# Single tiles among the whole tiles of a mixture of experts, and straight programs for its loops

### Which function is being tuned?

```python
xn = _layernorm(x, axis=-1)
s = _L0_attn_ref(xn, ...)                 # linear attention
g = _silu(_L0_ffn_ref(xn, ...))           # layer 0: one expert per token (argmax)
x = x + s * g
xn = _layernorm(x, axis=-1)
s = _L1_attn_ref(xn, ...)                 # recurrence in chunks
g = _silu(_L1_ffn_ref(xn, ...))           # layer 1: two experts per token (top 2)
x = x + s * g

# layer 0, per expert
h = relu(layernorm_e(disp) @ W1[e] + b1[e]);  y = disp + h @ W2[e] + b2[e]
# layer 1, per expert
h = gelu(flat @ w1[e] + b1[e]);  acc += (h @ w2[e] + b2[e]) * routing[:, e]
```

### What was edited?

The singles are no longer the last nine tiles: in layer 0 tiles 7, 11, 15, ... 39 are single, in layer 1 tiles 7, 15, ... 71. The numbers of whole and single tiles stay. The tables of experts (TE) and of first rows (TR) are written with strides to match, and the tables of the singles are made within the first three tiles instead of four. The loops over tiles are written out on every engine, so that a tile's number is a constant in the program.

```diff
+FIRST_SINGLE, PERIOD = 7, (4, 8)
...
+def single(la, t):
+    n = t - FIRST_SINGLE
+    return n // PERIOD[la] if n >= 0 and n % PERIOD[la] == 0 else None
...
 def blocks(la, t):
-    return 1 if isinstance(t, int) and t >= WHOLE[la] else HALVES
+    return HALVES if single(la, t) is None else 1
...
-        def tile_rounds(eng, la, first, end, body):
-            start, stop = first, WHOLE[la] - 2
-            while start < WB + 1 or (stop - start) % WB:
-                body(start, start % WB, start // WB)
-                start += 1
-            rounds(eng, start, stop - start, body, WB)
-            for t in range(stop, end):
+        def each_tile(first, end, body):
+            for t in range(first, end):
                 body(t, t % WB, t // WB)
...
             def load(t, q, use):
-                if isinstance(t, int) and t == WHOLE[la]:
+                if t == FIRST_SINGLE:
                     hold(sp, singles_made, la + 1)
...
-                if not (isinstance(t, int) and t < WB):
-                    v.wait_ge((f.y_out0, f.y_out1)[q % 2], stored_at(la, t, q, use, WB))
+                if t >= WB:
+                    v.wait_ge((f.y_out0, f.y_out1)[q % 2], stored(la, t - WB))
...
-                if isinstance(t, int) and 1 <= t <= WB:
-                    (ends, rows_of, past, singles)[t - 1]()
+                if t == 1:
+                    ends()
+                    rows_of()
+                if t == 2:
+                    past()
+                if t == 3:
+                    singles()
...
-            tile_rounds(v, la, 1, n - 1, body)
+            each_tile(1, n - 1, body)
```

More of the change, by code:

```diff
@@ L95, in all, with of_singles, of_whole @@
         return self.base + self.n
+def single(la, t):
+    n = t - FIRST_SINGLE
+    return n // PERIOD[la] if n >= 0 and n % PERIOD[la] == 0 else None
 def blocks(la, t):
-    return 1 if isinstance(t, int) and t >= WHOLE[la] else HALVES
+    return HALVES if single(la, t) is None else 1
 def stored(la, t):
     return 16 * sum(blocks(la, u) for u in range(t % 2, t + 1, 2))
[L108 to L112, removed]
+def of_singles(table, la):
+    n = PERIOD[la]
+    first = FIRST_SINGLE + 1 - n
+    return table[:, first:first + n * SINGLES].rearrange("p (a b) -> p a b", b=n)[:, :, n - 1]
+def of_whole(table, numbers, la):
+    n = PERIOD[la]
+    first = FIRST_SINGLE + 1 - n
+    pieces = [(table[:, 0:first], numbers[:, 0:first])] if first else []
+    return pieces + [(table[:, first:first + n * SINGLES].rearrange("p (a b) -> p a b", b=n)[:, :, 0:n - 1],
+                      numbers[:, first:first + (n - 1) * SINGLES].rearrange("p (a b) -> p a b", b=n - 1))]
 def program(nc, a, out):
@@ L308, in program @@
         H_EXPERT = th(2 * E + 1)
+        H_TE = th(SINGLES)
         H_PAST = th(SINGLES, 2 * E + 1)
@@ L413, in load_rows @@
             n = blocks(la, t)
-            at = sp.value_load(TR[0:1, bass.ds(t, 1)], min_val=0, max_val=disp[la].shape[0] // P - n)
+            at = sp.value_load(TR[0:1, t:t + 1], min_val=0, max_val=disp[la].shape[0] // P - n)
             sp.dma_start(F_D[q][:, 0:n, :], disp[la].rearrange("(t p) d -> p t d", p=P)
@@ L421, in load @@
             def load(t, q, use):
-                if isinstance(t, int) and t == WHOLE[la]:
+                if t == FIRST_SINGLE:
                     hold(sp, singles_made, la + 1)
-                e = sp.value_load(TE[0:1, bass.ds(t, 1)], min_val=0, max_val=E - 1)
+                e = sp.value_load(TE[0:1, t:t + 1], min_val=0, max_val=E - 1)
                 if la == 0:
@@ L435, in load @@
                 load_result(sp, la, e, q)
-            tile_rounds(sp, la, WB, TILES[la], load)
+            each_tile(WB, TILES[la], load)
         def pool_store_y(pool, la):
@@ L447, in store @@
                         in_=F_Y[q % 2][:, h, :], in_offset=None).then_inc((f.y_out0, f.y_out1)[q % 2], 16)
-            tile_rounds(pool, la, 0, TILES[la], store)
+            each_tile(0, TILES[la], store)
         def all_stored(sp, la):
@@ L704, in result @@
                 pe.wait_ge(f.y_kept if la else E0.summed, t + 1)
-                if la and isinstance(t, int) and t == 1:
+                if la and t == 1:
                     pe.wait_ge(RW.s_kept, CREDIT + G)
@@ L729, in pe_experts @@
                 result(0, 0, 0)
-            tile_rounds(pe, la, 1 + la, n - 1, body)
+            each_tile(1 + la, n - 1, body)
             hidden(n - 1, (n - 1) % WB, (n - 1) // WB)
@@ L1019, in act_experts @@
                 last_keep()
-                tile_rounds(act, la, 2, TILES[la], lambda t, q, use: hidden(t, q))
+                each_tile(2, TILES[la], lambda t, q, use: hidden(t, q))
                 return
@@ L1025, in act_experts @@
             hidden(0, 0)
-            tile_rounds(act, la, 1, n - 2, both)
+            each_tile(1, n - 2, both)
             for t in (n - 2, n - 1):
@@ L1283, in tiles @@
                 step(v.tensor_scalar(tef, tef, float(E - 1), None, ALU.min))
-                v.tensor_copy(TE[:, 0:n], tef)
+                for table, numbers in of_whole(TE, tef, 0):
+                    v.tensor_copy(table, numbers)
                 step(v.tensor_tensor(D_TT, D_TT, CNT[:, 3, :].unsqueeze(1).to_broadcast([P, n, E]), ALU.mult))
@@ L1288, in tiles @@
                 step(v.scalar_tensor_tensor(out=tef, in0=ITILE[:, 0:n], scalar=2.0, in1=tef, op0=ALU.mult, op1=ALU.add))
-                v.tensor_copy(TR[:, 0:n], tef).then_inc(counts_made, 1)
+                for table, numbers in of_whole(TR, tef, 0):
+                    last = v.tensor_copy(table, numbers)
+                last.then_inc(counts_made, 1)
             return stats, variances, scales, choose, count, slots, begins, tiles
@@ L1423, in tiles @@
             def tiles():
-                n, tef = WHOLE[1], TEF[:, 0:WHOLE[1]]
+                n = WHOLE[1]
+                (te, number), = of_whole(TE, R_TR, 1)
+                (tr, row_of), = of_whole(TR, R_TR, 1)
+                (tef, number), = of_whole(TEF, R_TR, 1)
                 v.tensor_tensor(CNT[:, 4, :], CNT[:, 0, :], CNT[:, 1, :], ALU.subtract)
@@ L1429, in tiles @@
                                      CNT[:, 2, :].unsqueeze(1).to_broadcast([P, n, E]), ALU.is_ge))
-                step(v.tensor_reduce(tef, R_TT, AX.X, ALU.add))
-                step(v.tensor_scalar(tef, tef, float(E - 1), None, ALU.min))
-                v.tensor_copy(TE[:, 0:n], tef)
+                step(v.tensor_reduce(R_TR, R_TT, AX.X, ALU.add))
+                step(v.tensor_scalar(tef, number, float(E - 1), None, ALU.min))
+                v.tensor_copy(te, tef)
                 step(v.tensor_tensor(R_TT, R_TT, CNT[:, 4, :].unsqueeze(1).to_broadcast([P, n, E]), ALU.mult))
@@ L1435, in tiles @@
                 step(v.scalar_tensor_tensor(out=R_TR, in0=ITILE[:, 0:n], scalar=2.0, in1=R_TR, op0=ALU.mult, op1=ALU.add))
-                v.tensor_copy(TR[:, 0:n], R_TR).then_inc(tiles_made, 1)
+                v.tensor_copy(tr, row_of).then_inc(tiles_made, 1)
             names = "choose chosen weights running_totals begins slots tiles"
@@ L1584, in past @@
                 table(v.tensor_tensor(H_PART, H_PAST, wide(H_EXPERT), ALU.mult))
-                v.tensor_reduce(TEF[:, WHOLE[la]:TILES[la]], H_PART, AX.X, ALU.add)
+                v.tensor_reduce(H_TE, H_PART, AX.X, ALU.add)
                 table(v.tensor_tensor(H_PAST, H_PAST, wide(H_STEP), ALU.mult))
             def singles():
-                tef = TEF[:, WHOLE[la]:TILES[la]]
+                tef = of_singles(TEF, la)
                 v.tensor_reduce(H_PART[:, 0, 0:SINGLES], H_PAST, AX.X, ALU.add)
-                table(v.tensor_scalar(tef, tef, float(E - 1), None, ALU.min))
-                v.tensor_copy(TE[:, WHOLE[la]:TILES[la]], tef)
+                table(v.tensor_scalar(tef, H_TE, float(E - 1), None, ALU.min))
+                v.tensor_copy(of_singles(TE, la), tef)
                 table(v.scalar_tensor_tensor(out=H_PART[:, 1, 0:SINGLES], in0=ITILE[:, 0:SINGLES], scalar=2.0 * WHOLE[la],
                                              in1=H_PART[:, 0, 0:SINGLES], op0=ALU.add, op1=ALU.add))
-                v.tensor_copy(TR[:, WHOLE[la]:TILES[la]], H_PART[:, 1, 0:SINGLES]).then_inc(singles_made, 1)
+                v.tensor_copy(of_singles(TR, la), H_PART[:, 1, 0:SINGLES]).then_inc(singles_made, 1)
             kd = Steps(f.dst_steps, 3 if la else 1)
@@ L1616, in destinations @@
                 c = F_C[q % 2][:, 0:m]
-                v.tensor_tensor(c, first, TEF[:, bass.ds(t, 1)].to_broadcast([P, m]), ALU.not_equal
+                v.tensor_tensor(c, first, TEF[:, t:t + 1].to_broadcast([P, m]), ALU.not_equal
                                 ).then_inc(f.dst_steps, kd.one())
@@ L1625, in destinations @@
                     return
-                v.tensor_tensor(DST[:, q, 0:m], c, NO_ROW[:, t - WHOLE[la]:t - WHOLE[la] + 1], ALU.min
+                v.tensor_tensor(DST[:, q, 0:m], c, NO_ROW[:, single(la, t):single(la, t) + 1], ALU.min
```

(10 more changed lines are left out.)

### What does the profiler show before the change?

One profiled execution on the slowest core, in us unless ns is written; L12 is line 12 of the kernel. 1 busy time (PEld: TensorE's weight loads), 2 busy tenths in 40 slices (PEclk: granted clock), 3 DMA queues, 4 the chain that ended last, 5 costly groups with the idle time before them and its releaser, 6 DMA issues.

```text
span 995.1 us, 20613 instructions
## 1 busy us (share of the span) xinstructions
PE 850.0 (85%) x5482; PEld 770.1 (77%) x5482; DVE 677.8 (68%) x1859; ACT 486.8 (49%) x1117; POOL 513.1 (52%) x503
## 2 busy tenths in 40 slices
PE   5998995999995497879999999998999999999700
PEld 4778884899984496768888888887899999999700
DVE  7677784655553978898999999995444444444456
ACT  6477642767764572124444444434344443434356
POOL 2336462455552001477888888771455454545435
PEclk9899997999998556889999999998999999999965
DMA  6931015677775201011111111044677777777678
GB/s 176 387 129 42 25 57 147 190 202 215 211 205 165 109 1 42 22 46 43 50 44 54 43 56 45 30 125 126 193 209 208 212 206 207 210 210 195 193 229 285
DMA packets 152225, 137.97 MB, mean 139 GB/s; under 512 B 14254, under 2 KB 124812, under 8 KB 150892
## 3 DMA queue, kind: packets, MB, share of 16 engines
q1 hardware_dynamic: 139436, 111.05, 38.7%
q0 software_dynamic: 12736, 26.31, 7.7%
HBM read 90.92 MB, written 42.19 MB: 134 GB/s over the span
## 4 chain that ended last, share of the span: by engine, by line
PE 52%; DVE 19%; issue 10%; DMA 7%; ACT 6%; POOL 3%; SPq 2%; DVEq 1%; POOLq 1%; ACTq 0%; PEldq 0%
PE PS L697 15%; PE PS L709 15%; PE PS L759 5%; PE PS L780 4%; DVE ARENA L1765 3%; DMA ybuf<-ARENA,DST 3%; DMA ARENA<-ybuf 2%; PE PS L598 2%; POOL disp L499 2%; DVE XN L1806 2%; PE PS L781 2%; ACT XN_ROWS L864 2%; PE PS L687 2%; DVE B L1781 2%; PE PS L537 1%
## 5 line engine op out<-in xcount | busy, mean ns | idle before, releaser
L445 POOL DMA_INDIRECT ybuf<-ARENA,DST x206 | 197.8, 960 | 238.8 <-DVE ARENA L1681 126.7
L1001 ACT ACTIVATE ARENA<-PS,ARENA 128x256 f32<-128x256 f32 (+1 forms) x448 | 167.6, 456 | 167.5 <-PE PS L697 135.0
L697 PE MATMUL PS<-ARENA,XN 128*128 128x256 f32 (+1 forms) x896 | 204.3, 372 | 12.8 <-issue 7.4
L709 PEld LDWEIGHTS PS<-XN,ARENA 128*128 128x128 f32 x1648 | 200.8, 193 | 5.7 <-ACT ARENA L1001 1.1
L709 PE MATMUL PS<-XN,ARENA 128*128 128x128 f32 x1648 | 203.2, 276 | 0.7 <-ACT ARENA L1001 0.7
L697 PEld LDWEIGHTS PS<-ARENA,XN 128*128 128x128 f32 x896 | 156.2, 194 | 34.6 <-issue 13.4
L780 PE MATMUL PS<-XN,TOEP 128*128 128x256 f32 x512 | 153.6, 382 | 1.5 <-POOL XN L2027 1.5
L2036 POOL DMA_INDIRECT disp<-XN_ROWS,POS x128 | 128.5, 1004 | 38.4 <-issue 38.4
L2027 POOL TENSOR_TENSOR XN<-ARENA 128x1024 f32<-128x1024 f32 x48 | 92.2, 1949 | 94.7 <-ACT ARENA L1075 94.1
L781 PEld LDWEIGHTS PS<-XN,TOEP 128*128 128x128 f32 x512 | 97.6, 191 | 13.0
L499 POOL DMA_INDIRECT disp<-XN_ROWS,POS x64 | 63.6, 993 | 82.3 <-DVE POS L1264 60.7
(11 more groups left out here) (277 smaller groups left out, 1382.6 us busy)
## 6 DMA issues: line engine op xcount, KB each, us to landing
XN<-in_L_ffn_w SPq DMA_DIRECT2D x144, 256.0 KB
XN<-in_L_ffn_W SPq DMA_DIRECT2D x80, 256.0 KB
ARENA<-disp SPq DMA_DIRECT2D x94, 130.0 KB, 2.3
disp<-XN SPq DMA_DIRECT2D x10, 1040.0 KB, 15.9
ARENA<-ybuf SPq DMA_DIRECT2D x32, 256.0 KB, 4.5
X<-in_L_attn_x SPq DMA_DIRECT2D x16, 256.0 KB, 4.5
ARENA<-ybuf SPq DMA_DIRECT2D x8, 512.0 KB, 5.3
ARENA<-XN_ROWS SPq DMA_DIRECT2D x16, 256.0 KB, 2.6
```

What stands on the lines that cost most here:

```text
L445: pool.indirect_dma_start(out=ybuf, out_offset=bass.IndirectOffsetOnAxis(ap=DST[:, q, h:h + 1], axis=0), in_=F_Y[q % 2][:, h, :], in_offse ...
L697: last = pe.matmul(PS[:, 2 + 2 * par + c // 2, (c % 2) * SLOT:(c % 2) * SLOT + n], F_W1[q][:, c * P:(c + 1) * P], F_X[par][:, 0:n], start= ...
L709: last = pe.matmul(PS[:, 6 + par, h * D:(h + 1) * D], F_H[par][:, c, h * P:(h + 1) * P], F_W2[q][:, c, :], start=(c == 0), stop=(c == FC - 1))
L1001: last = nc.scalar.activation(F_H[par][:, c, 0:n], PS[:, 2 + 2 * par + c // 2, (c % 2) * SLOT:(c % 2) * SLOT + n], func, bias=F_PAR[par][: ...
```

### How fast was the old version?

| what | value |
|---|---|
| median of 3 runs | 993.28 us (989.78 to 993.78) |
| profiled execution, its span | 997.4 us, 995.1 us |
| busy: TensorE, VectorE, GpSimd, ScalarE | 850.0, 677.8, 513.1, 486.8 us |
| 800 to 850 us (layer 1): TensorE busy, clock, DMA share | 49.87 us, 1.00, 0.76 |
| 750 to 800 us (layer 1): TensorE busy, clock, DMA share | 49.84 us, 1.00, 0.76 |
| 290 to 310 us (layer 0, singles): TensorE busy, clock, DMA share | 16.37 us, 0.91, 0.74 |
| 920 to 940 us (layer 1, singles): TensorE busy, clock, DMA share | 15.70 us, 1.00, 0.77 |
| start of hidden, four tiles of layer 1 one after the other | 844.26, 847.99, 851.72, 855.62 us |

### Did it help?

Run time went up by 1.8%.

The changed kernel takes 1010.39 us (median of 4 runs, 1007.22 to 1014.18) against 993.11 us before: a ratio of 1.0182, 95% interval 1.0136 to 1.0228. It is slower by 17 to 18 us. The profiled execution took 1007.22 us, with a span of 1005.4 us against 995.1 us.

What follows compares the result with a forecast made beforehand. TensorE was taken to set the pace in both layers' expert stages. 993.3 - 13.1 (tail) - 3.4 (loop steps) + 19 (stalls) + 1 (tables) = 997 us, range 981 to 1006 us.

Steps and rivals of the forecast that it cites:

- gain at the tail: End of both layers: the last singles lose 6.7 and 6.4 us beyond their matmuls; moving them removes 13.1 us.
- stalls at the singles: Eight inner singles per layer: TensorE stalls about 1.2 us at each, as VectorE waits for an earlier store; 19 us added.
- gain of 3.4 us from the written-out loops: TensorE's step across an iteration, 3.90 against 3.73 us, is dropped by straight programs: 3.4 us over 20 iterations.
- 1 us for the tables: Start of the layers: making the singles' tables a tile earlier costs perhaps 1 us.
- The rival named in the prediction: Inner singles stall only 0.2 us each, 3 us in all, giving 981 us; faster by over 0.5% had chance 0.32.

### Why was the prediction wrong?

The prediction was 997 us, with 1006 us as its upper end; the kernel took 1010.4 us. It forecast a small loss, as the difference of a gain at the tail (13.1 us) and stalls at the singles (19 us), a gain of 3.4 us from the written-out loops and 1 us for the tables.

**The main cause of the loss: VectorE waits for the store of the rows finished four tiles back, that store is almost on TensorE's path, and a half-sized tile among whole ones shortens the time that hides it.** This mechanism was forecast and held; of the some 18 us lost it brings 11 through the places of the half-sized tiles (the singles), and the written-out loops bring 7. With the store buffers doubled, so that VectorE waits for a store twice as old, and nothing else changed, the kernel took 976.9 us instead of 1010.4. With doubled buffers spreading the singles gained 10 us (976.9 against 988.9 us with singles at the end); with the buffers as they are it cost 11 us (1010.4 against 1001.4, each taken as a ratio to the kernel before of its own chip).

**The step that failed is the written-out loops: forecast as a gain of 3.4 us, measured as a loss of about 7 us.** With the singles at the end and all loops written out the kernel took 1001.4 us, 0.70% more than before (0.47 to 0.92%). The prediction counted only what goes away: a longer step of TensorE at the end of an iteration, 3.90 against 3.73 us from the start of one tile's first multiplication (its hidden part) to the next tile's. A gain was there: with the loops of all engines but TensorE written out the kernel was 0.38% faster than before, 3.8 us. That this is so near to 3.4 us is luck in part: TensorE's own loop was kept in that kernel, and in the trace of the kernel before the longer steps at 19 of the 20 ends of an iteration add up to only 1.8 us, where 19 times 0.17 us would be 3.2 us. (The other end, the first of layer 0, has a step of 4.82 us, and still one of 4.76 us where those four loops are written out.)

What the prediction left out is that a program has to be fetched. TensorE's program alone, written out, made the kernel 0.45% slower (0.23 to 0.66%). In a loop TensorE fetches nothing in the middle of the layer; written out, it fetches a 16 KB packet about every 18 us. Of the 72 stores of a block in 140 us four then took over 3.5 us, up to 4.07, each with such a packet in flight, against one of 75 in the kernel before (3.57 us). The store had only 0.2 us of slack, and four tiles behind each of the four TensorE's step was 4.68 to 5.20 us instead of 3.73: it was busy for 136.5 us of 140 against 139.7. With the deeper buffers, all loops written out and the singles at the end, eight such fetches and seven stores above 3.5 us fell into these 140 us, and TensorE was busy for all of them; that kernel took 988.9 us, 0.65% less than the kernel before. That the late stores carry this loss is shown by that run. That the fetch makes them late is read from packets: the last packet of one such store ran at 760.96 us, as the fetch of 760.00 us ended, when the other 31 had been done by 760.08. No run keeps the long program and takes its fetches away. The Trainium skill, "DMA: Bandwidth & Descriptors", section on queues, rings and completion order, says that a DMA engine takes turns between queues and finishes a whole packet of one before it goes on to the next; a packet of 0.97 us, with the store's last one right behind it, agrees with that.

**The price of moving the singles was mis-sized as well:** forecast 19 (stalls) - 13.1 (tail) = 5.9 us, measured 11. The stalls were longer than the 1.2 us each: the two steps behind each single but the last of a layer took together 1.6 us more than with deeper buffers on average (0.3 to 4.1 us), 26 us over the 16 of them instead of 19. The longest pause read here, 2.43 us of idle and then a hidden part of 3.57 us instead of 1.97, stands where a late store (3.52 us, with a fetch in flight) and a single met. The gain at the tail, without any store wait, was 10 us and not 13.1. The 13.1 was also misread: the lines it ends on are the results of the second-to-last singles, while the last ones end at 314.2 and 947.0 us; to there the same reckoning gives 16.1 us. What makes the loss at the tail with deep buffers is SyncE's own issue, some 3 us a tile where a single needs 1.9 us of matmuls.

**The rival named in the prediction, that most stores land well before they are needed and a single stalls for only 0.2 us, fell**: they stall for 1.6 us on average. GpSimd's written-out program is not what costs: with it alone put back into a loop the time stayed at 1012.9 us. Pauses of up to 4.5 us of GpSimd before a store stand in that trace too, so what they cost is not shown; with doubled buffers and the singles spread one of 4.12 us is left, and TensorE goes on without a stall. The tables, made a tile earlier, were given 1 us; no run has them alone, but with singles at the end and all written out the first eight tiles of the two layers, in which they are made, take 66.1 us in the trace against 66.5 before.

What stays open: the losses do not add up. TensorE alone +0.45% and the others alone -0.38% make +0.07%, but all together cost +0.70%. With all written out seven stores from 728 to 868 us took over 3.5 us, with TensorE alone four, but these are one execution each, and no run shows why more of them are late.

### What carries over to other kernels?

Before half-sized work is moved among whole pieces, look for what is hidden behind a whole piece: here a store, 0.2 us short of the path, ate the gain and more, and two more buffers of finished rows (with four more sets of row numbers) turned a loss of 1.8% into a gain of 1.7%. Writing out a loop takes away its branches but is not free: the program has to be fetched, its packets run among those of the data, and what is close to the path feels it. When a change holds two parts, run each alone; here each of the two cost time, and both through the wait for the same store.

### What did the runs show of the hardware?

TensorE's clock fell after a stall of 2.4 us. The windows of the changed kernel around it, from the stall on (PEclk is the column after the busy times):

```profile
832.80:835.20 2.40, 0.01 (x1) 0.00 (x0) 0.95 (x5) 0.51 (x2) 0.23 (x1) 0.97 0.85 250
835.20:838.80 3.60, 3.57 (x10) 2.94 (x11) 1.33 (x7) 0.00 (x0) 0.96 (x1) 0.54 0.61 187
838.80:842.00 3.20, 3.20 (x26) 3.05 (x25) 0.65 (x2) 1.57 (x4) 0.16 (x1) 1.00 0.03 11
```

TensorE did nothing for 2.4 us, then worked for 3.6 us at 0.54 of the clock, close to the lower of its two levels (1.2 of 2.4 GHz), and was back at 1.00 in the next stretch. So this stall cost 2.4 us and then 1.6 us more (3.57 against 1.97 us for the same eight matmuls). A longer pause does not always do it: in the kernel before TensorE was idle for 3.11 us among the singles of layer 1 (925.41 to 928.52 us) and worked on at a granted clock of 1.00.

The packets that bring the program have two sizes: 16 KB for TensorE and 8 KB for the others. The Trainium skill, "Runtime: NRT & Kernel Launch", section Terms, says that an engine's instruction memory is refilled in blocks of 16 KiB. For TensorE the trace agrees (0.11 MB in 7 packets); for the others the packets are half of that (0.09 MB in 11).
